# First chunk of the projection stage: three output tiles taken by quarters of the inner dimension, with x in four loads, a reordered normalization and filler matmuls

**Profile.** One profiled execution on the slowest core, in us unless ns is written; L12 is line 12 of the kernel. 1 busy time (PEld: TensorE's weight loads), 2 busy tenths in 40 slices (PEclk: granted clock), 3 DMA queues, 4 the chain that ended last, 5 costly groups with the idle time before them and its releaser, 6 DMA issues.

```text
span 3360.4 us, 65126 instructions; the slowest of 8 cores (3354.9 to 3360.4 us)
## 1 busy us (share of the span) xinstructions
PE 3315.9 (99%) x26216; PEld 1488.4 (44%) x26216; DVE 1778.7 (53%) x1809; ACT 1498.9 (45%) x1552; POOL 165.6 (5%) x141
## 2 busy tenths in 40 slices
PE   7999999999999999999999999999999999999999
PEld 3344444444444444444444444444444444444444
DVE  6442443443478888878788787888872111000000
ACT  2221221222477777777777777777773222000000
POOL 1221221211000000000000000000000000000000
PEclk9999999999999999999999999999999999999999
DMA  7466475663501222202122021220204553430300
GB/s 242 109 196 187 127 201 169 178 170 96 154 16 26 53 52 48 57 2 66 39 53 52 3 65 40 53 52 4 64 27 138 189 175 126 161 108 32 113 32 32
DMA packets 135765, 311.18 MB, mean 93 GB/s; under 512 B 24984, under 2 KB 74136, under 8 KB 122416
## 3 DMA queue, kind: packets, MB, share of 16 engines
q1 hardware_dynamic: 130736, 290.22, 29.5%
q0 software_dynamic: 4736, 16.80, 1.9%
HBM read 201.43 MB, written 105.54 MB: 91 GB/s over the span
## 4 chain that ended last, share of the span: by engine, by line
PE 96%; DMA 1%; DVE 1%; issue 1%; ACT 1%; SPq 0%; DVEq 0%; ACTq 0%
PE ps_s L428 20%; PE ps_a L449 9%; PE ps_c L481 7%; PE ps_a L471 5%; PE ps_x L449 4%; PE ps_s L401 3%; PE ps_s L402 3%; PE ps_s L403 3%; PE ps_x L471 2%; PE ps_s L397 2%; PE ps_s L398 2%; PE ps_s L399 2%; PE ps_s L509 2%; PE ps_s L533 2%; PE ps_s L511 2%; PE ps_s L510 2%
## 5 line engine op out<-in xcount | busy, mean ns | idle before, releaser
L958 DVE SCALAR_TENSOR_TENSOR plo<-p 128x1024 bf16<-128x1024 f32 x1024 | 1191.7, 1217 | 307.6 <-ACT p L668 304.8
L668 ACT ACTIVATE p<-ps_s,nsh 128x1024 f32<-128x1024 f32 x1024 | 1134.3, 1116 | 421.4 <-PE ps_s L428 408.9
L449 PE MATMUL ps_a<-p,vh 64*128 64x512 bf16 x2752 | 631.5, 385 | 2.0 <-issue 2.0
L449 PE MATMUL ps_x<-p,vh 64*128 64x512 bf16 x1344 | 410.9, 385 | 0.0
L428 PE MATMUL ps_s<-qh,kh 64*128 64x512 bf16 x2048 | 400.3, 377 | 4.9 <-ACT p L668 3.5
L428 PE MATMUL ps_s<-qh,kl 64*128 64x512 bf16 x2048 | 401.6, 376 | 0.0
L428 PE MATMUL ps_s<-ql,kh 64*128 64x512 bf16 x2048 | 400.5, 375 | 0.0
L449 PEld LDWEIGHTS ps_a<-p,vh 64*128 64x128 bf16 x2752 | 197.0, 94 | 161.5 <-issue 22.8
L481 PE MATMUL ps_c<-p,ones 128*32 128x512 bf16 x2048 | 260.5, 395 | 1.5 <-issue 1.5
L428 PEld LDWEIGHTS ps_s<-qh,kh 64*128 64x128 bf16 x2048 | 121.0, 93 | 311.5 <-issue 286.4
L481 PE MATMUL ps_c<-plo,ones 128*32 128x512 bf16 x2048 | 242.9, 379 | 0.0
(11 more groups left out here) (248 smaller groups left out, 4735.8 us busy)
## 6 DMA issues: line engine op xcount, KB each, us to landing
xn<-xN SPq DMA_DIRECT2D x32, 512.0 KB, 10.0
xt<-xT SPq DMA_DIRECT2D x16, 1024.0 KB, 14.3
V_s<-vt SPq DMA_DIRECT2D x16, 1024.0 KB, 5.0
vh<-V_s SPq DMA_DIRECT2D x16, 1024.0 KB, 11.8
wst<-wblk SPq DMA_DIRECT2D x24, 512.0 KB, 9.2
WH_s<-eoh SPq DMA_DIRECT2D x40, 256.0 KB, 4.3
WL_s<-eol SPq DMA_DIRECT2D x40, 256.0 KB, 5.1
KH_s<-ehi SPq DMA_DIRECT2D x64, 128.0 KB, 5.4
```

What stands on the lines that cost most here:

```text
L449: op = tensor.matmul(dst, vh[h % 2][rows, kp + 16 * j], pup[i % PRING][rows, j * 512:(j + 1) * 512, 1], start=(kp == 0 and j == 0), stop=( ...
L668: scalar.activation(out=p32[i % PRING][:], in_=ps_s[i % 2][:], func=AF.Exp, scale=0.125, bias=nsh[:, h // 2:h // 2 + 1]).then_inc(s_p32, 1)
L958: vector.scalar_tensor_tensor(out=plo[i % PRING][:], in0=p32[i % PRING][:], scalar=PSCALE, in1=pup[i % PRING][:, :, 1], op0=ALU.mult, op1= ...
```

**Timings so far.**

| what | value |
|---|---|
| time, median of 3 | 3364.69 us |
| profiled execution, its own time | 3361.96 us |
| its span, slowest core (3) | 3360.4 us |
| spans of all cores | 3354.9 to 3360.4 us |
| TensorE busy | 3315.9 us, 99% |
| mean granted TensorE clock, core 3 | 0.997 |
| TensorE busy, 25.40 to 37.50 us | 10.33 of 12.10 us |
| TensorE busy, 37.50 to 110.00 us | all of it |
| TensorE busy, 110.00 to 130.00 us | 14.45 of 20.00 us |
| VectorE busy, 90.00 to 110.00 us | 17.80 of 20.00 us |
| ScalarE starts to evacuate tiles 0, 1, 2, 3 | 37.60, 42.78, 47.96, 53.14 us |
| first-chunk matmul | 0.43 us apart up to 36.8 us, 0.22 us apart behind it |

**Task.**

```
xn = _layernorm(x)                       # x: 4 x 4096 x 1024
qkv = einsum('bnc,dc->bnd', xn, qkv_w) + qkv_b
attn = softmax(q @ k^T * 64**-0.5)       # 16 heads of 64
a = (attn @ v) @ proj_w^T + proj_b
idx = top_k(xn[:, 0] @ Wr + br, 2)       # two experts per batch entry
f = mean over the two experts of gelu(xn @ W1[e] + b1[e]) @ W2[e] + b2[e]
return x + a + f
```

**Modification.** The first three output tiles of chunk 0 are no longer made one after the other. TensorE takes inner blocks 0 and 1 of tiles 0, 1 and 2, then blocks 2 and 3 of all three, and so on; each quarter waits for the part of `xl` that it reads. Ten matmuls of 512 columns on a tile of ones stand between the two broadcasts and these tiles. The transposed x of chunk 0 comes in four loads of 512 KB instead of two of 1 MB, the last two behind weight pieces 1 and 2. VectorE subtracts the mean from the first part after the first broadcast, before the second, and the order of subtraction, multiplication, low parts and weight pieces 0 to 3 is new on VectorE and ScalarE.

```diff
+            tensor.wait_ge(s_pool, 2)
+            for k in range(10):
+                tensor.matmul(bank[3], ones32[:, 0:1].broadcast_to([128, 128]), sq[3][:], start=True, stop=True)
+            for cp in range(4):
+                for n in range(3):
+                    hi, lo, piece = wtile(n)
+                    if cp == 0:
+                        tensor.wait_ge(s_wl, piece + 1)
+                    if n == 0:
+                        tensor.wait_ge(s_xl, cp + 1)
+                    for ci in (2 * cp, 2 * cp + 1):
+                        tensor.matmul(bank[n], hi[:, ci], xh[0][:, ci], start=(ci == 0), stop=False,
+                                      skip_group_check=True)
+                        tensor.matmul(bank[n], hi[:, ci], xl[0][:, ci], start=False, stop=False,
+                                      skip_group_check=True)
+                        op = tensor.matmul(bank[n], lo[:, ci], xh[0][:, ci], start=False, stop=(ci == DC - 1),
+                                           skip_group_check=True)
+                    if cp == 3:
+                        op.then_inc(s_mm, 1)
-            for n in range(NT):
+            for n in range(3, NT):
...
             w_hi(0)
             ln0_hi(0)
+            w_hi(1)
+            w_hi(2)
             ln0_hi(1)
-            w_hi(1)
             ln0_hi(2)
             ln0_hi(3)
-            w_hi(2)
             w_hi(3)
...
-            def ln0_norm(q):
+            def ln0_sub(q):
                 qs = slice(2 * q, 2 * q + 2)
-                vector.wait_ge(s_xt0[q // 2], 16)
+                vector.wait_ge(s_xt0[q], 16)
+                vector.wait_ge(s_b0, 1)
+                vector.tensor_tensor(out=xt[:, qs], in0=xt[:, qs],
+                                     in1=bank[7].unsqueeze(1).broadcast_to([128, 2, 512]),
+                                     op=ALU.subtract).then_inc(s_sub, 1)
+
+            def ln0_mul(q):
+                qs = slice(2 * q, 2 * q + 2)
                 vector.wait_ge(s_b0, 2)
-                for j, (op, done) in enumerate(((ALU.subtract, s_sub), (ALU.mult, s_mul))):
-                    if j == 1:
-                        vector.wait_ge(s_sub, q + 1)
-                    vector.tensor_tensor(out=xt[:, qs], in0=xt[:, qs],
-                                         in1=bank[7 - j].unsqueeze(1).broadcast_to([128, 2, 512]),
-                                         op=op).then_inc(done, 1)
+                vector.wait_ge(s_sub, q + 1)
+                vector.tensor_tensor(out=xt[:, qs], in0=xt[:, qs],
+                                     in1=bank[6].unsqueeze(1).broadcast_to([128, 2, 512]),
+                                     op=ALU.mult).then_inc(s_mul, 1)
...
-            ln0_norm(0)
+            ln0_sub(0)
             w_lo(0)
-            ln0_norm(1)
+            ln0_mul(0)
+            ln0_sub(1)
             ln0_lo(0)
-            ln0_norm(2)
+            w_lo(1)
+            ln0_mul(1)
+            w_lo(2)
             ln0_lo(1)
-            ln0_norm(3)
+            ln0_sub(2)
+            ln0_mul(2)
+            ln0_sub(3)
             ln0_lo(2)
-            w_lo(1)
+            ln0_mul(3)
+            w_lo(3)
             ln0_lo(3)
-            w_lo(2)
-            w_lo(3)
...
+            gpsimd.memset(sq[3][:], 1.0).then_inc(s_pool, 1)
...
-            def ld_xt0(half):
-                sync.dma_start(out=xt[:, 4 * half:4 * half + 4, :],
-                               in_=xT[4 * half:4 * half + 4, :, 0:512].rearrange("c p t -> p c t")
-                               ).then_inc(s_xt0[half], 16)
+            def ld_xt0(q):
+                sync.dma_start(out=xt[:, 2 * q:2 * q + 2, :],
+                               in_=xT[2 * q:2 * q + 2, :, 0:512].rearrange("c p t -> p c t")
+                               ).then_inc(s_xt0[q], 16)
...
             ld_xt0(1)
             ld_w0(1)
             ld_w0(2)
+            ld_xt0(2)
+            ld_xt0(3)
             ld_w0(3)
```

More of the change, by code:

```diff
@@ L247, in build_nc @@
         s_xn0 = [sem(f"s_xn0{i}") for i in range(4)]
-        s_xt0 = [sem(f"s_xt0{i}") for i in range(2)]
+        s_xt0 = [sem(f"s_xt0{i}") for i in range(4)]
         s_dg = sem("s_dg")
@@ L390, in _ @@
                 for ci in range(DC):
-                    if n == 0 and ci % 2 == 0:
-                        tensor.wait_ge(s_xl, ci // 2 + 1)
                     if c > 0 and r == 0 and ci in (0, 4):
@@ L805, in router_scores @@
                 vector.reduce_sum(rsd[:, 2:3], wrb[:], axis=AX.X)
-                vector.wait_ge(s_pool, 2)
+                vector.wait_ge(s_pool, 3)
                 vector.tensor_scalar(out=id8[:], in0=idi[:], scalar1=0, scalar2=None, op0=ALU.is_equal)
```

**Forecast.** TensorE was taken as the bound over the whole run, VectorE in the first 37 us; an earlier chunk 1 chain and relieved DMA queue gave 3 us, 3364.7 - 3 = 3361.7 us, 8 in 10 between 3356.0 and 3365.0.

**After the run.** Run time stayed within half a per cent, up by 0.43%.

The changed kernel took 3378.58 us (median of seven executions; six lie between 3376.51 and 3380.13 us, the seventh took 3486.55 us). The seven executions of the kernel before are four between 3363.18 and 3365.33 us and three between 3694.64 and 3802.50 us. The ratio of the six to the four is 1.0043 with a 95% interval from 1.0031 to 1.0054: slower, by some 14 us. Executions of 3,400 to 4,000 us, in which cores were held at a lower clock for longer, occur with both kernels; whole times are compared without them, and from such executions only those cores are used that show a mean clock of 0.994 or more.

A forecast was written before the change was run, and what follows sets the result against it.

The forecast's parts named there:

- The sum in the prediction: Whole kernel: earlier chunk 1 chain (piece 6 1.4 us earlier, DMA queue relieved by up to 4 us), taken as 3 us in all.
- The bound: First 37 us: VectorE bounds, normalizing x and splitting weights; the last low part of x ends near 37.8 us, against 34.7 before.
- TensorE comes out of the first tiles 6.2 us earlier: Tiles 0 to 2, each short of one quarter, 18 matmuls at 0.22 us, end near 41.7 us instead of 47.9.
- Little of that reaches the end: After the third tile: of the 6.2 us only about 3 us reach the end, as the chain behind it decides.
- the chain of chunk 1: Weight piece 6, chunk 1's rows (13.79 us), statistics, HBM trip (10.41 us), then full VectorE until piece 19; piece 6 1.4 us earlier.
- TensorE was to wait longer than 5.6 us ahead of tile 16: TensorE already waits 5.6 us for weight piece 19; coming earlier, it waits longer.
- The fillers cost nothing: Ten filler matmuls ahead of the first tiles: no cost, as TensorE waits there anyway.
- The ways to a slower time: Strongest named: bunched loads and evacuations delay chunk 1 by 3 us more than they relieve it, 3368 us; slower given 0.03.
- a delayed chain of chunk 1 with a stretch at half clock: Chunk 1: net 3 us delay from bunched loads and evacuations, half-clock stretch behind the longer wait, 3368 us; slower given 0.03.
- the upper end of 3365.0 us: Whole kernel: top of the forecast range from 3356.0 us, held 8 times in 10.

The follow-up runs named there:

- run 35: Not a run's label but a count: the unedited kernel before ran 35 times in one measurement; 11 executions without any fall, median 3362.6 us.

**Why the prediction was wrong.**

The prediction said 3361.7 us, 3 us less than the 3364.69 us of the kernel before. Measured were 3378.58 us, some 14 us more.

**The main cause of the measured outcome is a fall of TensorE's granted clock on one or two pairs of cores, to 0.81 of full speed for 159 us.** In the profile of the changed kernel cores 0, 1, 4 and 5 fell for 159.4 us each. Core 0 made its matmuls 0.26 us apart instead of 0.22 us from 43 to 202 us; by 200 us it was 97 matmuls behind core 3, which is 21 us at 0.22 us each. The four ended at 3372 to 3379 us, the other four at 3352 to 3356 us. Over six of the seven executions of that measurement (the seventh had longer falls) the cores of fallen pairs ended at 3375 us (median), the others at 3354 us. A fall costs its pair 21 us, and the time is that of the slowest core.

**The falls are not peculiar to the change.** (A "fall" is such a stretch at 0.81.) The unchanged kernel, profiled on another chip, had four cores at 3378 to 3380 us and a clock of 0.99, and four at 3354 to 3359 us; it fell at about 0.9 ms, in the attention. Where it was run 35 times, 24 executions had falls, short or long. On a chip where both kernels had a fallen pair in every execution, the changed one took 3379.84 us and the one before 3383.78 us (ratio 0.9985, 0.9969 to 1.0002). With the ten fillers taken out of the changed kernel the falls were there as well, one of them at 127 us, in the first chunk.

**Like against like the change is faster, by what was forecast.** In the last two measurements, on two chips, 14 executions of the changed kernel and 20 of the one before had no fall on any core: medians 3359.5 and 3362.6 us, a difference of 3.1 us (95% interval by resampling 2.1 to 4.5 us), or 0.09%. Core by core the gain is 4.0 to 4.3 us. The sum in the prediction was 3 us.

Point by point:

- *The bound.* It was said that in the first 37 us VectorE sets the pace and that the new order would let the last low part of x end near 37.8 us, since it waits for ScalarE's last weight conversion. On core 3 of a profile of the changed kernel without a fall it ended at 37.45 us, behind an idle time of 2.20 us for that conversion. Right.
- *TensorE comes out of the first tiles 6.2 us earlier.* In the same profile ScalarE began to evacuate tile 3 at 46.91 us instead of 53.14 us: 6.2 us. Right. With the three tiles one after the other again, but all else of the change kept, two cores that had the same early fall of 15.1 us with and without the quarters began tile 16 at 125.6 and 128.1 us instead of 119.3 and 119.8 us, so the quarters carry the gain.
- *Little of that reaches the end, because the chain of chunk 1 decides (weight piece 6, the load of chunk 1's rows, their statistics, the trip through HBM).* Right in the main: tile 16 began 3.8 us earlier in the mean of the cores, not 6.2; the forecast took 3 us. One detail was wrong: TensorE was to wait longer than 5.6 us ahead of tile 16. That wait stayed (5.5 us, as did the 2.8 us ahead of tile 20), and the longer waiting appeared ahead of Q tiles instead, 0.9 to 3.0 us. The sizes along the chain agree only in the mean of cores: 1.2 us at weight piece 6, where 1.4 us was said, and 3.1 us at the subtraction, over five cores that range from 0.9 us later to 6.5 us earlier.
- *The fillers cost nothing.* Right: 3354.5 us without them, 3354.8 us with them (medians of cores without a fall). Nor did they bring anything that shows in the time.
- *The ways to a slower time.* The step that failed is here, and in the range. The sum had no term for a clock below full, and no reason was given; the profile that it rested on is one execution, with a mean clock of 0.997. The only way to a slower time that it named was a delayed chain of chunk 1 with a stretch at half clock, 3368 us; the runs showed that chain earlier, not later, and instead a pair of cores that falls to 0.81 for 159 us, worth 21 us on the slowest core and seven times the effect of the change. That had no term, and the upper end of 3365.0 us left no room for it.

The Trainium skill, page TensorE: Matmul & The Clock Gate, Part 1, speaks of a peak-current limiter that takes the clock to 13/16 once three cores of a die run dense matmuls, and holds it while the load lasts. 13/16 is 0.8125, and the profiles' 0.81 agrees. The rest agrees only in part, and there the measurement decides: a fall took a pair of cores and not always the die (cores 0 and 1 at a mean of 0.990, cores 2 and 3 of the same die at 0.998), it ended after 159 us with TensorE still busy, and 34 of the 76 executions of the two kernels in the last two measurements, with all eight cores at work, had none.

**What stays open.** In the first measurement all seven executions of the changed kernel had a fallen pair, and four of the kernel before (3363.18 to 3365.33 us) had times that leave room for none. But three of these four had been measured earlier (they stand ahead of the prediction); of the four executions that came with the changed kernel's, one took 3363.18 us and three took 3694.64 to 3802.50 us, times that came in later measurements only with long falls. In the four later measurements the two kernels did not differ in this way. So either that measurement was unlucky, or on that chip, at that time, the earlier dense matmuls set off the early fall. A fall at 43 to 51 us was seen in profiles of kernels with fillers on two occasions and in neither profile of the kernel before, but no profile of the kernel before was taken beside either. On a third occasion cores 0 and 1 fell at 127 us in the changed kernel without fillers and at about 130 us in the kernel before with fillers, so a fall in the first chunk needs neither the fillers nor the quarters by itself. What sets off a fall was not found.

**What to carry to other kernels.**

A change of 0.1% can't be judged by the slowest of eight cores when a fall of the clock moves that core by 20 us: look first at span and clock of each core, and compare cores without a fall with cores without a fall. When two kernels differ by so little, run both in turn on one chip, and again on another, before believing that the difference is the kernel's. For the change itself: freeing TensorE early is worth only what the slowest chain behind it gives up, here 3 to 4 us of the 6.2 us. Shortening the round trip of the next chunk's statistics would be the place to look for more; that was not tried.

**What the runs showed of the hardware.**

- Between full and half clock the traces show a third level, 0.8125 by their clock records: matmuls of 512 columns 0.26 us apart instead of 0.22 us.
- It comes to neighbouring pairs of cores together: in one profile 160.2 us on both cores 0 and 1 and 160.9 us on both 2 and 3, with none on the other four. In the first measurement and on two other chips it lasted 158 to 163 us a time, on another occasion 4 to 15 us a time; the chip with the short falls had them in every execution then, and at a later time 17 of 29 executions had none.
- Three places recur: 43 to 51 us, soon after the first dense matmuls; 127 to 130 us, soon after TensorE's wait ahead of tile 16; and about 0.9 ms, where the attention begins.
- With zeros instead of ones in the ten fillers cores fell all the same, cores 4 to 7 in every execution, as they did with the kernel before, which has no fillers. The Trainium skill (TensorE: Matmul & The Clock Gate, Part 1) says that operands of all zeros or all ones do not trip the limiter; this fits, but the run could not test it, as the matmuls on real data ran in it too.
